# A graph layer on one core: SyncE fetches the table rows of five edge tiles and of the last five edges

**Trace summary.** How to read it: one execution, slowest core, us unless ns; L and a number is a source line. 1 busy time by engine, 2 the same in 40 slices (tenths; PEclk the granted TensorE clock), 3 DMA queues, 4 the chain that set the end, 5 groups by cost and what they waited for, 6 DMA issues and landing times.

```text
span 606.4 us, 17517 instructions
## 1 busy us (share of the span) xinstructions
PE 566.2 (93%) x4048; PEld 527.6 (87%) x4048; DVE 487.0 (80%) x1813; ACT 424.7 (70%) x1420; POOL 432.8 (71%) x451
## 2 busy tenths in 40 slices
PE   6777799999999999999999999989999899999995
PEld 5767699999988988898898989889988899999995
DVE  5659679988887878888877878878878769888883
ACT  5792877667776777677768776777777777777770
POOL 3744777777777777777777777777777777777760
PEclk9789899999999999999999999999999989999998
DMA  9737444444554445545544554455445535554441
GB/s 297 254 111 253 142 118 130 123 133 133 139 154 142 123 141 152 141 125 145 154 138 122 150 148 137 126 149 154 132 121 152 152 112 145 154 143 134 135 127 42
DMA packets 57932, 87.72 MB, mean 145 GB/s; under 512 B 12166, under 2 KB 39018, under 8 KB 57906
## 3 DMA queue, kind: packets, MB, share of 16 engines
q0 software_dynamic: 19968, 54.55, 32.2%
q1 hardware_dynamic: 37520, 32.22, 17.3%
q10 hardware_dynamic: 418, 0.64, 0.3%
HBM read 71.44 MB, written 9.75 MB: 134 GB/s over the span
## 4 chain that ended last, share of the span: by engine, by line
PE 57%; DMA 12%; DVE 10%; issue 8%; POOL 4%; ACT 4%; DVEq 3%; ACTq 1%; SPq 1%; POOLq 0%
PE bank L648 28%; PE bank L624 20%; DMA arena<-table,src_i 10%; POOL arena L483 4%; PE bank L632 3%; DVE arena L1102 2%; PE bank L610 2%; ACT arena L831 2%; ACT room L825 1%; PE bank L536 1%; DVE room L1085 1%; DMA blocks<-in_blocks 1%; PE bank L556 1%; PE bank L528 1%; DVE sel L1029 1%
## 5 line engine op out<-in xcount | busy, mean ns | idle before, releaser
L483 POOL DMA_INDIRECT arena<-table,src_i x416 | 404.1, 971 | 131.2 <-issue 100.9
L831 ACT ACTIVATE arena<-arena,y_sb 128x64 f32<-128x64 f32 x1248 | 336.9, 337 | 133.3 <-DMA arena<-table,src_i 125.1
L648 PEld LDWEIGHTS bank<-sel,room 128*128 128x128 f32 x2496 | 310.1, 193 | 9.6 <-DVE room L1085 1.0
L648 PE MATMUL bank<-sel,room 128*128 128x96 f32 x2496 | 308.9, 274 | 0.8 <-DVE room L1085 0.8
L624 PE MATMUL bank<-w,room 100*128 100x256 f32 x832 | 223.3, 392 | 18.2 <-ACT room L825 18.0
L624 PEld LDWEIGHTS bank<-w,room 100*128 100x128 f32 x832 | 150.6, 194 | 40.0 <-ACT room L825 22.5
L1081 DVE TENSOR_TENSOR room<-bank,arena 128x384 f32<-128x384 f32 x208 | 113.9, 548 | 0.0
L1102 DVE TENSOR_TENSOR arena<-arena,bank 128x96 f32 x416 | 101.2, 243 | 10.7 <-PE bank L648 10.4
L1071 DVE TENSOR_TENSOR arena<-arena 128x128 f32<-128x128 f32 x208 | 59.6, 287 | 51.4 <-ACT arena L831 21.4
L1074 DVE TENSOR_TENSOR room<-bank,arena 128x256 f32<-128x256 f32 x208 | 86.3, 415 | 0.0
L825 ACT ACTIVATE room<-bank 100x512 f32<-100x512 f32 x104 | 60.1, 579 | 10.2 <-PE bank L610 10.2
(11 more groups left out here) (100 smaller groups left out, 204.8 us busy)
## 6 DMA issues: line engine op xcount, KB each, us to landing
el<-el_parts SPq DMA_DIRECT2D x156, 60.0 KB
arena<-table,src_i POOLq DMA_INDIRECT x416, 2.7
out_nodes<-x_sb SPq DMA_DIRECT2D x25, 128.0 KB
normed<-arena SPq DMA_DIRECT2D x23, 128.0 KB
normed<-arena SPq DMA_DIRECT2D x92, 32.0 KB
el_parts<-arena SPq DMA_DIRECT2D x9, 240.0 KB, 3.6
x_sb<-in_x SPq DMA_DIRECT2D x2, 768.0 KB, 6.9
table<-arena SPq DMA_DIRECT2D x2, 768.0 KB, 3.8
```

The costliest lines, as they stand in the source:

```text
L483: nc.gpsimd.indirect_dma_start(g_rows[:, t % SLOTS, :], None, table[:, :], bass.IndirectOffsetOnAxis(src_i[:, t:t + 1], 0)).then_inc(gathe ...
L648: last = nc.tensor.matmul(msg_ps[q % 2][:, tt, g:g + SELS, :], pr[:, block * MUL:block * MUL + P], s, start=True, stop=True)
L831: last = nc.scalar.activation(out[:, m, :], g_rows[:, slot, (1 + m) * MUL:(2 + m) * MUL], ACT.Copy, scale=y(1 + m))
```

**Timings so far.**

| what | value |
|---|---|
| measured time, median of 3 | 612.81 us (605.6, 612.81, 613.23) |
| profiled execution: its own time | 608.17 us |
| profiled execution: span | 606.4 us |
| busy in the span | PE 566.2 (93%), PEld 527.6 (87%), DVE 487.0 (80%), POOL 432.8 (71%), ACT 424.7 (70%) |
| granted TensorE clock, mean | 0.977 of full speed |
| HBM traffic | 134 GB/s over the span |
| DMA queues, share of 16 engines | software (GpSimd's gathers) 32.2%, hardware (SyncE's) 17.3% |

**Reference program.**

```python
h = relu(layernorm(x))
x0, x1 = split(h)                                  # 64 scalars, 64 vectors
f0, f1 = fctp(x0, x1, W_li0, W_li1) / sqrt(deg)    # the table: one row of 256 per node
m0, m1 = fctp(x0, x1, W_lm0, W_lm1)
ew = silu(el @ W_mlp1 / sqrt(10)) @ W_mlp2 / sqrt(100)   # per edge, el: 10 values an edge
wa, wb, wc, wd = split4(ew)
g0, g1 = f0[src], f1[src]                          # a table row for every edge
m0a = wa * g0 * y0
m0b = wb * einsum('eum,em->eu', g1, y1) / sqrt(3)
m1a = wc[:, :, None] * g0[:, :, None] * y1[:, None, :]
m1b = wd[:, :, None] * g1 * y0
s_mid = segment_sum([m0a, m0b], dst) / sqrt(deg)
v_mid = segment_sum([m1a, m1b], dst) / sqrt(deg)
o0, o1 = fctp(s_mid, v_mid, W_lo0, W_lo1)
out = x + sin(pi/8) * (m0, m1) + cos(pi/8) * (o0, o1)
```

**Change tried.** Slot 6 of iterations 5, 10, 15, 20 and 25 (five tiles of 128 edges) and the last tile of all, which holds five edges, are no longer gathered by GpSimd. SyncE's program, now unrolled over the iterations, loads the 645 row numbers into a row of SBUF, reads 13 at a time into registers, and issues one DMA for each row (1 KB) into a side tile: 52 rows in iteration 1, then 13 after each half of an iteration. When the 128 rows of a tile are there, it copies the side tile into slot 6 by one DMA. The five rows of the last tile are fetched and copied after the last of the five tiles. ScalarE and VectorE wait for that copy in the five tiles, for which their loops are nested by rounds of five iterations. Two of the five moves into the stage become one, and the loads of the second two halves at the start come in the loop, behind the waits on the stored edge inputs.

```diff
@@ -45,11 +45,15 @@
 LEAD = 6
 BEHIND = 3
 SETTLED = BODY - 2 * LAG
+ROUND, AT = 5, 6
+SP_TILES = tuple(i * BODY + AT for i in range(ROUND, ITERS, ROUND))
+FIRST_ROWS, SOME_ROWS = 26, 13
+ROWS = len(SP_TILES) * P + LAST_EDGES
 EPS = 1e-5
 C_S, C_X = math.sin(math.pi / 8), math.cos(math.pi / 8)
 
 
-def gnn_layer(nc, x_nodes, src_t, dst_t, el_t, edge_y, attr_t, w_blocks, w_mlp1, w_mlp2, out):
+def gnn_layer(nc, x_nodes, src_t, dst_t, el_t, edge_y, attr_t, w_blocks, w_mlp1, w_mlp2, src_rows, out):
     f32, bf16, i32 = mybir.dt.float32, mybir.dt.bfloat16, mybir.dt.int32
     ALU, ACT, AX = mybir.AluOpType, mybir.ActivationFunctionType, mybir.AxisListType
 
@@ -99,6 +103,8 @@
         hid = view(2 * 4 * P)[0:HID, :].rearrange("p (s e) -> p s e", s=2)
         slow_sel = view(5 * P).rearrange("p (k j) -> p k j", k=5)
         el_sb = sb("el_sb", [P, SUPER * SUPER_X])
+        side = el_sb[:, 0:WIDTH]
+        row_i = el_sb[0:1, WIDTH:WIDTH + ROWS].bitcast(i32)
         x_sb = sb("x_sb", [P, NT, WIDTH])
         sel = sb("sel", [P, 2, HALF, SELS, WIN])
         sel_flat = sel[:, :, :, :, :].rearrange("p a t k j -> p (a t k j)")
...
@@ -265,6 +273,25 @@
 
         def el_cols(k):
             return E_CHUNKS[k] * SUPER_X, E_CHUNKS[k + 1] * SUPER_X
+
+        def wait_row(eng, i, T, r):
+
+            if isinstance(i, int) and i * BODY + T == ET - 1:
+                eng.wait_ge(last_placed, 16)
+            elif T % SLOTS == AT:
+                eng.wait_ge(gathered[AT], r[1] * 16 + 16)
+                if not (isinstance(r[0], int) and r[0] == 0):
+                    eng.wait_ge(placed, r[0] * 16)
+            else:
+                eng.wait_ge(gathered[T % SLOTS], i * (16 * BODY // SLOTS) + 16 * (T // SLOTS + 1))
+
+        def rounds(eng, body):
+            for i in range(ROUND):
+                body(i, (0, i))
+            with eng.Fori(1, ITERS // ROUND) as r:
+                with eng.Fori(0, ROUND) as j:
+                    body(r * ROUND + j, (r, r * (ROUND - 1) + j))
+            body(ITERS - 1, (ITERS // ROUND, ITERS - 1 - ITERS // ROUND))
 
         def flagged(eng):
             eng.wait_ge(flag_ready, 1)
@@ -349,22 +376,49 @@
             sp.wait_ge(w2_ready, 1)
             with sp.If(fl == 0):
                 sp.wait_ge(el_stored[0], 16 * PARTS)
-                for h in range(4):
-                    if h >= 2:
-                        sp.wait_ge(hid_mm, 2 * h - 2)
-                    load_el(0, h)
+                load_el(0, 0)
+                load_el(0, 1)
                 for k in range(1, NE):
                     sp.wait_ge(el_stored[k], 16 * PARTS)
+                sp.dma_start(row_i, src_rows).then_inc(row_src, 16)
+                sp.wait_ge(table_out, 5 * 16)
+                sp.wait_ge(row_src, 16)
+                regs = [sp.alloc_register(f"row_{k}") for k in range(SOME_ROWS)]
+
+                def fetch(at, n, p0, landed):
+
+                    sp.load(regs[0:n], row_i[0:1, at:at + n])
+                    for k in range(n):
+                        node = sp.snap(regs[k], min_val=0, max_val=NODES - 1)
+                        sp.dma_start(side[p0 + k:p0 + k + 1, :], table[bass.ds(node, 1), :]).then_inc(landed, 16)
+
+                def fetch_some(k, done, n):
+
+                    n = min(n, P - done)
+                    for a in range(0, n, SOME_ROWS):
+                        fetch(k * P + done + a, min(SOME_ROWS, n - a), done + a, rows_in[k])
+                    return done + n
+
+                def place(k, i):
+
+                    sp.wait_ge(rows_in[k], 16 * P)
+                    sp.wait_ge(prod_done, (i - 1) * 8 + AT // 2 + 1)
+                    sp.dma_start(g_rows[:, AT, :], side).then_inc(placed, 16)
+
+                def place_last():
+                    fetch(len(SP_TILES) * P, LAST_EDGES, 0, rows_in[-1])
+                    sp.wait_ge(rows_in[-1], 16 * LAST_EDGES)
+                    sp.wait_ge(prod_done, (ITERS - 1) * 8)
+                    sp.dma_start(g_rows[0:LAST_EDGES, SLOTS - 1, :], side[0:LAST_EDGES, :]).then_inc(last_placed, 16)
 
                 def move(i):
                     sp.wait_ge(add_done, i * BODY + (SETTLED - BODY))
-                    if not (isinstance(i, int) and i == BEHIND):
+                    if i > BEHIND:
                         sp.wait_ge(fin_done, i * 2 - 2 * BEHIND)
                     at = nodes_behind(i)
                     sp.dma_start(stage[:, 0:2, :], acc[:, 4:6, at]).then_inc(moved, 16)
-                    sp.dma_start(stage[0:MUL, 2, :], acc[0:MUL, 1, at]).then_inc(moved, 16)
+                    sp.dma_start(stage[0:MUL, 2:4, :], acc[0:MUL, 1:3, at]).then_inc(moved, 16)
                     sp.dma_start(stage[MUL:P, 2, :], acc[MUL:P, 0, at]).then_inc(moved, 16)
-                    sp.dma_start(stage[0:MUL, 3, :], acc[0:MUL, 2, at]).then_inc(moved, 16)
                     sp.dma_start(stage[MUL:P, 3, :], acc[0:MUL, 3, at]).then_inc(moved, 16)
 
                 def store_rows(i):
@@ -372,20 +426,24 @@
                     sp.wait_ge(fin_done, i * 2 + (2 - 2 * BEHIND))
                     sp.dma_start(out[nodes_behind(i), :], x_flat[:, bass.ds((i - BEHIND) * WIDTH, WIDTH)]).then_inc(rows_out, 16)
 
-                def two_rounds(s):
-                    for h in range(4):
-                        sp.wait_ge(hid_mm, s * 8 + (2 * h - 2))
-                        load_el(s, h)
-                        if h % 2 == 1:
-                            i = s * 2 + h // 2
-                            if not (isinstance(s, int) and i < BEHIND):
-                                move(i)
-                            if not (isinstance(s, int) and i < BEHIND + 1):
-                                store_rows(i - 1)
-
-                two_rounds(1)
-                with sp.Fori(2, SUPER) as s:
-                    two_rounds(s)
+                k, done = 0, 0
+                for i in range(1, ITERS):
+                    for h in range(2):
+                        sp.wait_ge(hid_mm, i * 4 + (2 * h - 2))
+                        load_el(i // 2, i % 2 * 2 + h)
+                        if h == 1 and i == SP_TILES[k] // BODY:
+                            place(k, i)
+                        if h == 1 and i >= BEHIND:
+                            move(i)
+                        if h == 1 and i >= BEHIND + 1:
+                            store_rows(i - 1)
+                        if h == 1 and i == SP_TILES[k] // BODY:
+                            sp.wait_ge(placed, k * 16 + 16)
+                            if i < ITERS - 1:
+                                k, done = k + 1, 0
+                            else:
+                                place_last()
+                        done = fetch_some(k, done, FIRST_ROWS if i == 1 else SOME_ROWS)
                 store_rows(ITERS - 1)
                 finish(ITERS - BEHIND)
             with sp.Else():
@@ -485,8 +543,9 @@
 
             with pool.If(fl == 0):
                 pool.wait_ge(table_out, 5 * 16)
-                for t in range(ET):
-                    gather(t)
+                for t in range(ET - 1):
+                    if t not in SP_TILES:
+                        gather(t)
             with pool.Else():
                 pool.wait_ge(g_hist, 1)
                 nc.gpsimd.memset(acc_flat, 0.0).then_inc(g_zeroed, 1)
...
@@ -832,12 +891,12 @@
                                                 scale=y(1 + m))
                 return last
 
-            def scaled_rows(i, q):
+            def scaled_rows(i, q, r):
                 if not (isinstance(i, int) and 8 * i + q < XB):
                     act.wait_ge(prod_done, i * 8 + (q + 1 - XB))
                 for tt in range(2):
                     T = 2 * q + tt
-                    act.wait_ge(gathered[T % SLOTS], i * (16 * BODY // SLOTS) + 16 * (T // SLOTS + 1))
+                    wait_row(act, i, T, r)
                     last = scale_rows(gy[:, q % XB, tt], T % SLOTS, lambda k: y_at(i, T, k))
                 last.then_inc(gy_ready, 1)
 
@@ -846,21 +905,19 @@
                     return y_sb[:, i * BODY + T, k:k + 1]
                 return y_flat[:, bass.ds((i * BODY + T) * 4 + k, 1)]
 
-            def body(i):
+            def body(i, r):
                 for c in range(4):
                     first = isinstance(i, int) and c == 0
                     if not first:
                         silu(i, c)
                     for q in (2 * c, 2 * c + 1):
-                        scaled_rows(i, q)
+                        scaled_rows(i, q, r)
                     if first:
                         silu(i, c)
 
             act.wait_ge(y_in, 16)
             with act.If(fl == 0):
-                body(0)
-                with act.Fori(1, ITERS) as i:
-                    body(i)
+                rounds(act, body)
             with act.Else():
                 act.wait_ge(g_deg, 1)
                 nc.scalar.activation(sdeg[:, :], deg[:, :], ACT.Sqrt).then_inc(g_sdeg, 1)
@@ -1054,10 +1111,10 @@
```

(18 more changed lines are left out.)

**Estimate beforehand.** The prediction took GpSimd's gathers as the bound: 612.8 us less 7.7 us for six gathers (1.276 us each) gives 605.1 us, with some friction 605.5 us; SyncE's added rows were to fit in its waiting. Range 598.5 to 613 us.

**Outcome.** Slower: a run takes 11.2% more time than it did.

With the change the kernel takes 676.8 us (median; 674.75 to 678.83) against 610.55 us before: a ratio of 1.1122, with a 95% interval of 1.1081 to 1.1162. It is slower by 11%, where 605.5 us had been forecast.

The account below looks back on a forecast made before the run.

Parts of the forecast that it names:

- GpSimd's gathers set the pace: In the loop GpSimd stays the limit, 20.2 us an iteration against TensorE's 19.3; six gathers fewer save 7.7 us at the end.
- A row costs about 0.45 us of SyncE's queue: On SyncE's queue, 26 one-row transfers an iteration at an estimated 0.45 us each add 11.7 us and fit.
- All waiting of the queue counts as room for the rows: SyncE's queue waits 240.4 + 85.3 us in some 23 iterations, about 14 us each, taken as room for the rows.
- The way named to the other side: On SyncE's queue, rows at 0.65 us or more delay edge inputs, giving about 630 us; slower by over 2%: chance 0.09.
- The copies, and the waits that ScalarE and VectorE gain, cost little: The slot 6 copy starts some two pairs before ScalarE wants it; waits gained by ScalarE and VectorE are small.

**Why the prediction was wrong.**

The main cause of the slowdown is that SyncE's queue, which issues every DMA in program order, was filled past its capacity: the row transfers fitted, and the reading of row numbers into registers, which had no price in the forecast, tipped it over. With one register load in place of 51, and all 645 row transfers kept as they stand, the kernel took 605.63 us, 0.9945 of the time before; with the 51 loads it took 676.8 us.

The sum shows why a part that small turns the result. SyncE's issue time over 25 iterations, added up from the traces, is about 271 us for the rows (645 at 0.42 us), 123 us for the loads, 64 us for the edge inputs (52 sets at 1.24 us) and 76 us for moves and stores (23 sets at 3.3 us); a row with a constant address takes 0.30 us. GpSimd's pace, which the queue has to keep, is 20.2 us an iteration (79 gathers of 1.276 us in five iterations).

| variant of the change | SyncE's work, us an iteration | time, us |
|---|---|---|
| constant rows, no load | 13.4 | 607.17 |
| rows from registers, one load | 16.4 | 605.63 |
| 12 of 13 rows constant, 51 loads | 18.5 | 611.14 |
| as made, all rows behind the first half's edge inputs | 21.2 | 654.04 |
| as made | 21.4 | 676.8 |

Below the pace nothing is paid, close to it a little, above it very much. The excess alone doesn't give the size: 1.2 us over the pace in 25 iterations is 30 us. But the queue also still waited 34.5 us for adds and finished output rows, and those come late when TensorE has waited for edge inputs. The two make an estimated 64 us of the 69.5 us by which the span of the change (672.9 us) exceeds that of the same kernel without the fetch (603.4 us). The loads alone don't make the kernel slow (with 12 of 13 rows constant and all 51 loads it took 611.14 us), nor do the rows alone; the two together do.

Step by step:

1. GpSimd's gathers set the pace, and six of them fewer give 7.7 us at the end. The pace was right, the size was not. With the fetch left out altogether, and everything else of the change kept, the kernel took 606.1 us, 0.9948 of before (0.9922 to 0.9973), some 3 us. GpSimd ended 11.3 us earlier in that run, but in the last iteration TensorE waited for ScalarE, restarted at a granted clock of 0.53 on the mean over 7 us (12 matmuls in 2.51 us instead of 1.31) and was itself the chain from 569 to 591 us. The chain that ended last showed this before as well, where TensorE took the chain over from 483 to 554 us after a similar stall; that GpSimd set the pace of the loop did not mean that it set the end.
2. A row costs about 0.45 us of SyncE's queue, 26 of them 11.7 us an iteration, and the queue waits some 14 us, "so the rows fit, with little to spare". This is the step that failed. The price of the transfer was right (0.42 us), but each row also needs its number in a register, and two loads of 13 numbers an iteration had no price in the sum. They took 122.7 us, 0.19 us a row. With them 26 rows took 10.9 + 4.9 = 15.8 us an iteration, more than the 14 us that were free. The Trainium skill, on the page "Runtime: NRT & Kernel Launch", section "Instruction fetch mechanics", says that a TENSOR_LOAD takes about 200 ns for each register, also in bulk; that page speaks of loads from HBM, and these read SBUF. By its figure 645 rows would take an estimated 129 us. This trace agrees for the longer loads (2.93 us for 13 registers and 2.54 us for 11, so 0.23 us for each), and not for 15 of the 51, which took 1.2 to 1.4 us for 13.
3. All waiting of the queue counts as room for the rows. It is so only in part. 240.4 of the 325.7 us of waiting lay ahead of the moves, and the next edge inputs come right behind the moves in the program. A batch of rows put there delays these inputs whatever the queue has waited before. The loop then closes: edge inputs, hidden layer, messages, adds, moves, rows, next edge inputs; in one iteration of the trace it took 24.0 us. With all 26 rows of an iteration put right behind the first half's edge inputs, and nothing else changed, the kernel took 654.04 us: that order is worth 23 us. Most of the loss stayed, and TensorE then waited for the second half's inputs, which the rows now delayed. With the rows at their first places and less work in the queue there was no such loss: 605.63 us with one register load, 607.17 us with constant rows.
4. The way named to the other side: if a row costs 0.65 us or more, the edge inputs come late, TensorE stalls 1 us or more in each of 25 iterations, and the time is about 630 us. This was the outcome in kind, with load and transfer at 0.61 us a row, a little under the 0.65 us named, and it was too small. The span grew by 66.5 us, 2.7 us an iteration. TensorE stood idle 39.5 us longer, and was busy 27.0 us longer with the same matmuls, since after a wait of 3.6 us the granted clock was 0.59 on the mean for 7 us, most of it at the 1.2 GHz level. The sum held no price for the restart.
5. The copies, and the waits that ScalarE and VectorE gain, cost little. That held: with the fetch left out they were all there, at 606.1 us.

Which register loads were short goes with where their numbers lie. In the three runs that kept all 51 loads (as made, with the rows behind the first half's edge inputs, and with 12 of 13 rows constant), the 48 loads whose first number stands at a multiple of four in the list of 645 (16 bytes) took 0.89 to 1.48 us, and the 105 others 2.52 to 3.22 us, without exception. A pause of the queue doesn't account for it: in the last of these a load 2.8 us behind a pause of 6.3 us took 3.20 us. Batches of 13 numbers put only the first, fifth and ninth of a tile's ten loads at such a place. If all 51 had taken some 1.3 us, the sum would be an estimated 19.1 us an iteration, under the pace; this was not run.

What stays open is why the place of the numbers goes with the time of a load, as no run varied it alone. How the 27 us of slower matmuls would change if TensorE were kept busy in the stalls was not tried either.

**What to carry to other kernels.**

Add up the whole issue time of a queue, the register loads and the address arithmetic with the transfers, against the pace that it has to keep: a queue in program order cost nothing here until it was full, and then held up everything behind it. Idle time of a queue is room only where nothing behind it in the program is needed soon, so read which wait holds the idle time, and what the next instruction after it is. And a resource that sets the pace of a loop need not set its end: cut it, and ask what was close behind it.

**What the runs showed of the hardware.**

- SyncE's register load from SBUF, of the 51 in the change: 13 values took 2.9 to 3.1 us in 30 cases and 1.2 to 1.4 us in 15, 11 values 2.5 to 2.8 us in 5, and 5 values 0.92 us in one. The 16 short ones are those whose first number lies at a multiple of 16 bytes in the list, in two other runs too.
- A transfer of one 1 KB row took 0.42 us of SyncE's queue with its address from a register and 0.30 us with a constant one; the DMA instruction itself was 0.23 and 0.25 us, and the difference lies in the register operation, the move and the gaps between them.
- 645 such transfers between the gathers did not slow GpSimd's: a gather was 971 ns busy before, 955 ns in the change and 962 ns with one register load for all.
